# Three edits around a layer of attention: filler matmuls at its start, the order of a DMA queue in its middle, the hand-over to the experts at its end

**Trace summary.** The page is one execution under the profiler, slowest core; times in us unless marked ns, Lnnn a source line. Parts: engine busy times, 40 slices in busy tenths (PEclk is TensorE's granted clock), DMA queues, the critical chain, the costliest instruction groups (busy, mean ns, idle before and its releaser), DMA issues.

```text
span 460.8 us, 7993 instructions
## 1 busy us (share of the span) xinstructions
PE 410.6 (89%) x2340; PEld 276.2 (60%) x2340; DVE 358.2 (78%) x891; ACT 335.8 (73%) x898; POOL 252.8 (55%) x276
## 2 busy tenths in 40 slices
PE   8979868898899899888798778989799999999995
PEld 6666656686567577553343323434258887887883
DVE  5768785867898879778978878898848778778763
ACT  4366558797688685789899969999946575675552
POOL 3303247886866775841453444536229865656653
PEclk9999999899999999995999979999999999999999
DMA  6730021131133653643049354301415333433640
GB/s 187 217 115 2 0 95 46 47 100 58 30 114 114 145 156 104 121 118 95 24 80 108 79 138 117 94 13 25 116 28 170 121 122 103 136 104 103 184 128 23
DMA packets 45675, 44.70 MB, mean 97 GB/s; under 512 B 5556, under 2 KB 33788, under 8 KB 45632
## 3 DMA queue, kind: packets, MB, share of 16 engines
q1 hardware_dynamic: 45632, 44.19, 35.6%
HBM read 37.73 MB, written 6.44 MB: 96 GB/s over the span
## 4 chain that ended last, share of the span: by engine, by line
PE 35%; ACT 14%; DVE 7%; issue 3%; DMA 2%; POOL 2%; SPq 2%; POOLq 0%; DVEq 0%; ACTq 0%
ACT EX L1191 11%; PE P L1254 9%; PE P L1256 8%; PE P L1255 8%; PE P L1276 3%; DVE nm L910 3%; PE P L1540 2%; DMA attention_rows<-O 2%; PE P L1528 2%; POOL hidl L469 1%; SPq L285 1%; PE P L1395 1%; DVE P L978 1%; PE P L1382 1%; DVE O L925 1%
## 5 line engine op out<-in xcount | busy, mean ns | idle before, releaser
L469 POOL TENSOR_TENSOR hidl<-tmp,hidh 128x512 fp32r<-128x512 f32 x116 | 149.2, 1295 | 75.7 <-ACT hidh L1143 70.0
L1191 ACT ACTIVATE EX<-P,nm 128x256 f32<-128x256 f32 x256 | 117.4, 531 | 7.4 <-DVE nm L910 6.9
L1143 ACT ACTIVATE hidh<-tmp 128x512 fp32r<-128x512 f32 x116 | 73.1, 630 | 44.7 <-DVE tmp L873 20.7
L910 DVE TENSOR_REDUCE nm<-P 128x4 f32<-128x1024 f32 x64 | 77.8, 1220 | 15.0 <-PE P L1528 14.6
L1254 PE MATMUL P<-XH,WH 128*128 128x512 f32 x176 | 75.4, 428 | 1.3 <-DVE O L925 0.5
L1256 PE MATMUL P<-XL,WH 128*128 128x512 f32 x176 | 69.7, 396 | 0.0
L1255 PE MATMUL P<-XH,WL 128*128 128x512 f32 x176 | 69.5, 395 | 0.0
L1191 ACT ACTIVATION_READ_ACCUMULATOR EX<-P,nm 128x1 f32 x256 | 67.3, 264 | 0.0
L513 POOL TENSOR_TENSOR qs<-qT,rz 128x128 f32<-128x128 f32 x64 | 25.0, 412 | 69.8 <-DVE rz L918 69.8
L873 DVE TENSOR_TENSOR tmp<-P,G 128x512 f32<-128x512 f32 x64 | 43.5, 687 | 25.1 <-ACT P L1164 15.3
L1254 PE MATMUL P<-hidh,WH 128*128 128x512 f32 x124 | 50.7, 408 | 11.6 <-POOL hidl L469 10.0
(11 more groups left out here) (140 smaller groups left out, 691.8 us busy)
## 6 DMA issues: line engine op xcount, KB each, us to landing
G<-gate_rows SPq DMA_DIRECT2D x56, 256.0 KB, 3.3
kv_parts<-kvs SPq DMA_DIRECT2D x16, 256.0 KB, 2.6
VS<-kv_parts SPq DMA_DIRECT2D x48, 64.0 KB
KS<-kv_parts SPq DMA_DIRECT2D x48, 64.0 KB
G<-gate_rows SPq DMA_DIRECT2D x8, 224.0 KB, 3.0
G<-gate_rows SPq DMA_DIRECT2D x8, 192.0 KB, 3.0
G<-gate_rows SPq DMA_DIRECT2D x8, 160.0 KB, 2.6
X<-in_x SPq DMA_DIRECT2D x4, 256.0 KB, 3.2
```

The costliest lines, as they stand in the source:

```text
L469: nc.gpsimd.tensor_tensor(hidl[:, u % 3, :], source, hidh[:, u % 3, :].bitcast(fp32), ALU.subtract).then_inc(s["low_ready"], 1)
L910: v.tensor_reduce(nm1[:, g % 4, 2 * h:2 * h + 2, :], P[:, bank:bank + 2, :].rearrange("p j (h s) -> p (j h) s", h=2), AX.X, ALU.max, negat ...
L1143: sc.activation(hidh[:, u % 3, :], source, ACT.Copy).then_inc(s["high_ready"], 1)
L1191: last = sc.activation(ex1(g, j)[:, h * S:(h + 1) * S], P[:, bank_s1(g, j), h * S:(h + 1) * S], ACT.Exp, bias=nm1[:, g % 4, j, h:h + 1], a ...
```

**Old kernel.**

- median of three runs: 465.63 us (463.03, 465.63, 466.53)
- the profiled execution: 462.62 us; its span 460.8 us
- PE / DVE / ACT / POOL busy: 89% / 78% / 73% / 55%
- mean granted TensorE clock: 0.975
- attention of layer 1, first to last exp: 202.6 to 333.5 us
- experts of layer 1: from 336.1 us to the end

**Task.**

```python
mod = (silu(L1_c) @ L1_wmod).reshape(8, 6, 1, -1)         # layer 1
h = layernorm(x) * (1 + ca) + sa
q, k, v = (h @ W + b for W, b ...)     # reshaped to (batch, 16 heads, 8, 256)
attn = softmax(einsum('bhdt,bhds->bhts', k, v) * temperature, axis=-1)
x = x + ga * einsum('bhdt,bhts->bhds', q, attn).reshape(b, t, d)
h = layernorm(x) * (1 + cb) + sb
g, u = h @ w_gate[e], h @ w_up[e]      # 8 routed experts of width 176, one shared
out = sum_e combine[:, e] * ((silu(g) * u) @ w_down[e])   # top 2 of 8
x = x + gb * (out + sigmoid(h @ shared_gate_w) * shared(h))
```

**Modification.**

1. **Filler.** In g = 0 and 1 PE waits for `y_sb` (bank 6 held the last output of layer 0) and issues four `dense` matmuls after the group's scores. The contexts of the last two groups lose theirs.
2. **Queue.** `attention_out(1)` moves ahead of `load_experts_1(1)`, the up weights. On POOL the four splits of the up weights move from g = 11, 13, 15, 17 to g = 14, 15, 16, 17.
3. **Hand-over.** `gate_up(0)`, `(1)` and `(2)` go ahead of the contexts of groups 29, 30 and 31. For that the banks change (`bank_g`, `bank_u`, `bank_y1`), `EX3` now holds the exps of every group with g % 4 = 1, so its last is 29, and DVE copies the outputs of groups 30 and 31 inside expert steps 1 and 2.

```diff
         def ex1(g, j):
-            return EX[:, g % 4, j, :] if g % 4 < 3 else EX3[:, j, :]
+            r = (g + 2) % 4
+            return EX[:, r, j, :] if r < 3 else EX3[:, j, :]
...
             kv_load(2)
+            attention_out(1)
             load_experts_1(1)
-            attention_out(1)
             attention_out(2)
...
-                for w, quarters in enumerate(((4, 5, 6, 7), (11, 13, 15, 17), (23, 25, 26, 27))):
+                for w, quarters in enumerate(((4, 5, 6, 7), (14, 15, 16, 17), (23, 25, 26, 27))):
...
             outputs(NG - 3)
-            outputs(NG - 2)
-            outputs(NG - 1)
...
                 p, i = divmod(n, C1)
+                if n in (1, 2):
+                    outputs(NG - 3 + n)
                 dve.wait_ge(s["u_ps"], n + 1)
...
-                    for _ in range(HPG):
+                    for _ in range(HPG if g < NG - 2 else 0):
                         dense(BANK_C1)
...
             for g in range(NG):
+                if g == NG - 1:
+                    pe.wait_ge(s["w1_low"], 12)
+                    gate_up(0)
                 for half in range(2):
...
+                if g < 2:
+                    pe.wait_ge(s["y_sb"], NP)
+                    for _ in range(HPG):
+                        dense(BANK_C1)
...
+            gate_up(1)
             for half in range(2):
                 context(NG - 2, half)
-            pe.wait_ge(s["w1_low"], 12)
...
-            gate_up(0)
+            gate_up(2)
             for half in range(2):
                 context(NG - 1, half)
...
-                if n >= 1:
+                if n >= 3:
                     gate_up(n)
...
-bank_y1 = [5, 4, 5, 4]
+bank_y1 = [5, 6, 5, 6]
...
 def bank_g(n):
-    return n % 2
+    return (3, 1)[n % 2]
...
 def bank_u(n):
-    return (2, 6, 3)[n % 3]
+    return (2, 0, 4)[n % 3]
```

More of the change, by code:

```diff
@@ L1544, in context, with gate_up @@
                     last.then_inc(s["c1_ps"], 1)
+            def gate_up(n):
+                p, i = divmod(n, C1)
+                if i == 0:
+                    pe.wait_ge(s["xl_ready"], NP + p + 1)
+                claim(bank_u(n), "bc_read", NP * E * C0 + n + 1)
+                split_mm(bank_u(n), FP + i * D, D, XH[:, p % 2, :], XL[:, p % 2, :], True, True).then_inc(s["u_ps"], 1)
+                claim(bank_g(n), "gact_ready", n + 1)
+                split_mm(bank_g(n), i * D, D, XH[:, p % 2, :], XL[:, p % 2, :], True, True).then_inc(s["g_ps"], 1)
             scores(0, 0)
```

**Outcome.** New time over old: 0.992, so faster.

The changed kernel takes 461.5 us in the median of 20 runs (456.24 to 465.32), beside 465.1 us for the kernel before (20 runs). The ratio is 0.992, with a 95% interval from 0.9896 to 0.9943: a gain of 0.8%, small but clear of no change, where 457.0 was forecast; it is under the 1% from which the prediction would have called it faster. In a second set, of 12 runs, the ratio was 0.9885 (0.984 to 0.9931). Runs more than 1.5% above the fastest of their kernel are left out of the ratios, among them one of 506 us at a mean clock of 0.747 in the last but one experiment, so a ratio can differ from that of the medians.

A forecast was written before the change was run, and what follows sets the result against it. ScalarE was taken to bound the later attention until 333.5, then TensorE the experts. Terms 1.0 + 3.4 + 3.2 = 7.6 us gave 455.0 against the profiled run, 456.9 by rate; forecast 457.0, range 453 to 461.5.

The forecast's parts named there:

- 3.2 us were booked: From attention to experts: step 3 begins 4.4 us earlier, less a 1.2 us stall; net 3.2 us, ends 1.5 and 4.4.
- some 4 foreseen: Experts' start: DVE waits some 4 us for step 4's gate row G, and TensorE stalls 1.2 us at step 7.
- 3.4 booked: Middle of the attention: earlier rows and up weights recover 3.4 us of ScalarE's 4.74 us gaps; ends 1.0 and 4.4.
- what I kept: Middle of the attention, 252 to 280: 1.3 us of ScalarE's 4.74 us gaps were expected to remain.
- VectorE's 1.28 us: Middle of the attention: the statistics' 1.28 us wait at 264.25, expected to go once batch 1's rows land earlier.
- what stands behind both (batch 2, the stores and loads of k and v) waits for groups that come later anyhow: SP's queue: moving batch 1's rows ahead of the up weights was claimed not to matter for later transfers; no size given.
- 1.0 us was booked: Start of the attention: two added lumps shrink ScalarE's 1.9 us of waits; gain 1.0 us, ends +1.5 and -0.7.
- if the clock stays at 1.00: Start of the attention: condition under which the lumps of contexts 0 and 1 save 0.85 us each.
- Rival 1: Start of the attention: the clock falls despite the filler; that term becomes -0.7, time 458.6 to 459; chance 14%.
- a deduction of 0.5 us: Start of the attention: 0.5 us taken off for statistics and residual work staying ahead of the same maxima on DVE.
- the 2.46 us gap: Middle of the attention: TensorE's 2.46 us idle at 266.88, expected to go and take the second clock fall with it.
- The two terms of the attention: Start and middle of the attention: 1.0 us from filler and 3.4 us from the queue order, out of ScalarE's gaps.

The follow-up runs named there:

- the last but one experiment: The changed kernel with the rows of batch 3 stored but not brought back (GpSimd takes those of batch 2): 458.2 us, ratio 0.9892 to the kernel before.
- no filler: The changed kernel without the two filler lumps of groups 0 and 1: 458.71 us, ratio 0.9906 to the kernel before.
- queue alone: The kernel before with batch 1's rows ahead of the up weights and the splits at groups 14 to 17: 460.65 us, ratio 0.992.
- change, again: The whole change unaltered, run again in a later set beside the kernel before: 460.1 us, ratio 0.9885.
- pair 2 halved: The changed kernel with pair 2's keys and values loaded in two halves, batch 1's rows issued between them: 459.44 us, ratio 0.9898.
- the tokens later: The changed kernel with layer 0's pair 3 tokens transposed back one group later, their sum and statistics too: 461.07 us, ratio 0.9954.

**Why the prediction was wrong.**

**Hand-over: right.** 3.2 us were booked, the profiles show 2.2 to 3.7. Step 3 came 5.4 us after the last exp (5.5 foreseen). G's wait was 3.2 us (some 4 foreseen), but TensorE's stall only 0.46 us, not 1.2.

**Queue: the size right by itself, the step wrong.** Alone it gave 3.8 us for 3.4 booked, and the gaps that remain are what I kept. But hardly by the rows of batch 1: they landed 4.0 to 12.1 us after issue in the kernels with this part, and neither end mattered. In the kernel before, GpSimd asked for them late and then waited only 0.49 us:

```profile
262.61 0.73 POOL L523 TENSOR_TENSOR SC<-SC,mrow 128x256 f32<-128x256 f32 x1 [0.49 <-DMA SC<-attention_rows]
```

What had made it late is its 4.09 us for the up weights: the scaling for group 12 came at 261.35, without that wait at 259.00 (no filler). I had put VectorE's 1.28 us down to the rows. (The order on SP and the splits' groups were moved together; no run moves one of them alone.) The step that failed is the sentence "what stands behind both (batch 2, the stores and loads of k and v) waits for groups that come later anyhow". I did not go on to the next transfer in that queue, the rows of batch 3, which go out behind the 24 loads of pair 3 and are asked for by GpSimd at group 20. With the new order these rows wait for the loads and not for their groups. The last copies of batch 2 and batch 3, the last loads and the issue of the rows, before and then in the change (its issue at 286.12 is shown above):

```profile
260.90 0.41 DVE L925 COPY O<-P 128x256 f32<-128x256 f32 x1
279.86 0.41 DVE L925 COPY O<-P 128x256 f32<-128x256 f32 x1
280.12 1.00 SPq L341 DMA_DIRECT2D KS<-kv_parts  x3
281.17 1.33 SPq L350 DMA_DIRECT2D attention_rows<-O  x4
```

```profile
266.62 0.41 DVE L926 COPY O<-P 128x256 f32<-128x256 f32 x1
281.92 0.41 DVE L926 COPY O<-P 128x256 f32<-128x256 f32 x1
284.24 1.83 SPq L342 DMA_DIRECT2D KS<-kv_parts  x3
```

With the middle freed, batch 3 is finished 15.3 us behind batch 2 instead of 19.0, but the issue of the loads ends 19.8 us behind batch 2 before and still 19.0 us in the change. So the finished batch stood for 0.9 us before, and for 3.8 us in the change; over all profiles 0.0 to 1.4 us in the three kernels with the old order and 3.1 to 5.6 with the new one, where pair 3 is loaded whole. From the issue on the rows took 6.6, 8.4 and 6.6 us with the old order and 8.0 to 13.3 with the new one. From 9.0 us on TensorE stood still for 2 us or more near 300, instead of 0.8, in every kernel that keeps the statistics in their place, and the clock fell there. Whether the new order slows the landing itself as well, and how, is open.

**Filler: wrong.** 1.0 us was booked, and 0 measured (464.81 beside 464.47). The step that failed is "if the clock stays at 1.00". Rival 1 (the clock falls anyway) had the outcome; the way was that the fall is put off to the next wait for VectorE, or comes before the lumps where layer 0 ends late. That VectorE becomes the limit stood in the working as a deduction of 0.5 us, and it is VectorE that TensorE waits for where the clock falls.

**The second fall.** That it goes with the 2.46 us gap was true of the queue part alone and not of the change: in both of its profiles the clock fell near 260, at a wait of 1.29 us that the kernel before has too (at 257.64). I had not counted this wait.

**Sum.** My terms gave 7.6 us, and the medians differ by 3.6. The two terms of the attention, 4.4 us, had to come out of ScalarE's idle time between the first and the last exp, 7.45 us before, and leave some 3.0. This is that time in us (length less ScalarE's busy time), eight groups to a column, in one profile of each kernel:

| kernel | groups 0-7 | 8-15 | 16-23 | 24-31 | all |
|---|---|---|---|---|---|
| before | 2.64 | 2.53 | 2.25 | 0.03 | 7.45 |
| queue alone | 2.54 | 1.15 | 0.03 | 0.03 | 3.75 |
| no filler | 2.71 | 1.13 | 0.03 | 0.07 | 3.94 |
| the change | 3.82 | 2.39 | 0.03 | 1.34 | 7.58 |
| change, again | 2.44 | 2.57 | 0.49 | 3.23 | 8.73 |
| batch 3 not brought back | 2.37 | 1.15 | 0.03 | 0.08 | 3.63 |

Against the queue part alone the change's first profile pays three times: 1.3 us at the start, 1.2 near 260 and 1.3 behind the late rows. Its second profile pays 1.4 near 260 and 3.7 behind the late rows. So these rows are the largest cost in one profile and one of three in the other, and nothing splits the medians like that. (The first profile loses another 3.3 us ahead of the first exp, which begins between 202.2 and 206.0 in the profiles.) A case "the new order frees one batch and makes a later one late" was in none of my rivals. That 13 of 32 runs came out at the forecast, mean 457.7, does not make its working right: the filler gave nothing, and what these runs were spared is not in any trace.

**What to carry to other kernels.**

When a transfer is moved ahead in a queue, follow the queue to its end: write down for each later transfer when its data are ready and when they are asked for, knowing that groups which you speed up will finish sooner while the loads ahead in the queue may not, and take the slowest rate that the trace shows for what stands ahead of it, not the one of this execution. Before adding filler to keep a clock up, look for the next long wait behind it: here the fall only moved there. And where an engine has no room in a group, as VectorE here, moving an operation by one group can cost more than the wait that it was to avoid.

**What the runs showed of the hardware.**

The 24 loads of keys and values don't have one speed. In the same 10 us (240 to 250) of two executions, queue alone and the change, the packets and their queue's share were:

```profile
DMA packets 1409, 1.27 MB, mean 127 GB/s; under 512 B 171, under 2 KB 1409, under 8 KB 1409
q1 hardware_dynamic: 1409, 1.27, 55.6%
```

```profile
DMA packets 943, 0.86 MB, mean 86 GB/s; under 512 B 103, under 2 KB 943, under 8 KB 943
q1 hardware_dynamic: 943, 0.86, 57.4%
```

The DMA engines are as busy, and a packet takes 16 x 10 us x 0.556 / 1409 = 63 ns in the one and 97 ns in the other. In the queue-alone execution the rate of this load stayed at 127 to 130 GB/s from 238 to 250, and that of the next one, of pair 3, rose from 90 (276 to 278) to 147 (286 to 288) with the engines' share at 0.56 to 0.60; why is open. The Trainium skill's "DMA: Bandwidth & Descriptors", section "Two DMAs through the same engine are not ordered", says that descriptors of one queue of a DMA engine start in order; the rows' landing times agree, 4.1 us from their issue behind the fast load and 9.9 behind the slow one.

A wait of 1.29 us of TensorE near 260 is in every kernel. The clock fell at it in the two profiles of the change, with pair 2 halved and with the tokens later; in the others it did not. All four have the filler and the new order; three more profiles with both, and all five with the new order and no filler, have no fall there, so whether the filler has a part in it is open. The Trainium skill's "TensorE: Matmul & The Clock Gate", Part 1, says that the window in which the chip looks at activity runs freely and doesn't start anew with a kernel; that agrees with a wait of one size having two outcomes, and no run here shows the window. A fall lasted about 10 us in some places (0.50 over 10.2 us in the earlier trace rows), about 7 in others (0.79 as the mean over 16 us there) and about 3.4 in others (217 to 222 at a mean of 0.66 in the change's second profile).

In the change's first profile VectorE's two operations on the key parts at 202.26 and 203.38 took 1.09 and 1.40 us beside two splits of GpSimd (201.91 to 204.5), against 0.76 and 0.43 before: part of the late end of layer 0 there, beside a wait of 3.59 us for gate rows ahead of them (2.59 before). The earlier trace rows had shown 0.54 for 0.24, and I had booked at most 0.30 for such a meeting.
